# Input projection of a Mamba block: the last block's z, the last token transposes and half of the squares of x change places

## The chip, the cores and the metric

The kernel runs on one core of a Trainium2 chip. The metric is the device time of one execution in microseconds; a run's profile is one more execution, and its span goes from the first to the last instruction. PE is TensorE, ACT is ScalarE, DVE is VectorE, POOL is GpSimd, SP issues the DMAs.

## The reference

A decoder layer on 2 x 1024 tokens of width 256: a Mamba mixer with an MLP, cross attention to 77 tokens, a feed-forward layer, each followed by a layer norm. The change lies in the mixer's input projection and at the head of its scan:

```python
h = rmsnorm(hidden_states, norm_w)
zxbcdt = einsum('bld,ed->ble', h, in_proj_w)
z, xBC, dt = split(zxbcdt, [D_INNER, D_INNER + CONV_DIM])   # 512 | 768 | 8
xBC = silu(causal_conv4(xBC, conv_w) + conv_b)
x, Bm, Cm = split(xBC, [D_INNER, D_INNER + D_STATE])        # 512 | 128 | 128
dt = softplus(dt + dt_bias)
dA = exp(dt * -exp(A_log))
# h = h * dA_t + dt_t * B_t x_t ; y_t = h C_t   over l
y = (ys + D * x) * silu(z)
return einsum('ble,de->bld', rmsnorm(y, ssm_norm_w), out_proj_w)
```

## The kernel before

Every engine has its program written out by hand, and semaphores tie them together; each engine works strictly in the order of its program. The 2048 tokens are 16 tiles of 128, in four blocks (i = 0 to 3) of four tiles. All matrix products are made of two parts, high and low, in three passes each.

For each block PE fills six channel tiles of the convolution, in pairs into two PSUM banks (`fill_conv(i, m)`, six matmuls of 512 columns), and z with dt for each token tile (`fill_z(i, t)`, twelve matmuls of 264 or 256 columns into banks 0 and 1, which all z fills share; one begins when ACT has drained the one before). Between them it transposes the convolved channels back to tokens (`to_tokens(f, i)`, four transposes each), fills the gram matrix, and transposes the next block's x (`transpose_input`).

ACT takes the last tap of each channel tile from PSUM (`start_conv`, in twos `start_pair`), DVE adds the other three taps of both tiles of a pair (`convolve(i, pair)`, six operations behind a small one for the halo of three tokens), and ACT applies silu (`silu(i, m)`). For blocks 1 and 3 the halo comes from the block before by way of POOL (`sum_halo`). A pair's banks are filled anew only when the convolution before the last is through.

The rms norm of x begins with squares on ACT (`square_x(k)`: four tiles of block k with their sums). POOL waits for the four sums of a block, makes the rstd (`rms_x`) and the normed block (`norm_x`), and after block 2's `norm_x(2)` the low part of the output weights (L615), then `sum_halo(1)` and `rms_x(3)`.

When all 16 z tiles are drained, POOL makes softplus of dt out of small dependent steps (`softplus`): three ahead of `dt_abs`, for which ACT's exponential (into `sp_u`) waits; DVE's `ratio()` (three operations) waits for that; the rest of POOL's steps wait for ratio. Its end, `log_decay_ready`, lets PE make the products with `pick` (into `pairs_filled`) and with the three selecting matrices (`edges_filled`). ACT copies the first into `a_pairs`, POOL spreads the decays of one step from it (`spread_decay`), PE makes the first decay product (`decay_filled`) and ACT exponentiates it for DVE. `keep_warm(0, 5)` are five matmuls whose result nobody reads, ahead of the wait for `log_decay_ready`. Exponentials and silu are in different tables of ACT, and the compiler puts a table load ahead of the first instruction that needs the other; the load itself waits for no semaphore, the instruction behind it does.

The scan then runs 16 steps of one tile each, both batches in turn.

Of the kernel before, what the change touches and what calls it, by code (L numbers as in the profile page):

```python
# [27 lines left out]
BLOCKS = TILES // BLOCK_TILES  # L28
# [104 lines left out]
def decoder_program(nc, d):  # L133
# [4 lines left out]
    ACT = mybir.ActivationFunctionType  # L138
# [3 lines left out]
    with ctx:  # L142
# [122 lines left out]
        sp_u = log_decay.rearrange("p t h -> p (t h)")  # L265
# [105 lines left out]
        class GatedMlp:  # L371
# [54 lines left out]
        PAIR_TAPS = 2 * (TAPS - 1)  # L426

        Z_ORDER = [(i, t) for i in range(BLOCKS - 2) for t in range(BLOCK_TILES)] \
            + [(2, 0), (2, 1), (3, 0), (2, 2), (2, 3), (3, 1), (3, 2), (3, 3)]

        def conv_bank(i, m):

# [368 lines left out]
        def _(act_e):  # L801
            def square_x(k):

                act_e.wait_ge(x_loaded[k], 16)
                for t in range(BLOCK_TILES * k, BLOCK_TILES * (k + 1)):
                    need(act_e, x_squared, t)
                    nc.scalar.activation(square_junk, stream[:, t, :], ACT.Square, accum_out=x_ss[:, t:t + 1]) \
                        .then_inc(x_squared, 1)
# [39 lines left out]
            def start_pair(i, pair):  # L848
                start_conv(i, 2 * pair), start_conv(i, 2 * pair + 1)

            def drain_z(i, t):

                act_e.wait_ge(z_filled, Z_ORDER.index((i, t)) + 1)
                if (i, t) == (2, 0):
                    act_e.wait_ge(win_low_ready, len(WIN_SPLITS))
                    act_e.wait_ge(wout_low_ready, 1)
                source = psum[:, 0:1024].rearrange("p (g c) -> p g c", g=2)[:, :, 0:HALF_Z]
                nc.scalar.activation(zs[:, BLOCK_TILES * i + t, :].rearrange("p (g c) -> p g c", g=2), source, ACT.Silu)
                nc.scalar.copy(dt[:, BLOCK_TILES * i + t, :], psum[:, HALF_Z:HALF_Z + SSM_HEADS]).then_inc(z_drained, 1)

            def silu(i, m):

                tiles = slice(BLOCK_TILES * i, BLOCK_TILES * (i + 1))
                act_e.wait_ge(taps_done, pair_end(i, m // 2) - 1 + m % 2)
                to = conv[:, m, :].rearrange("p (t s) -> p t s", s=P)
                to = cb[:, tiles, 0, :] if m == TILE_C else to
                nc.scalar.activation(to, conv[:, m, :].rearrange("p (t s) -> p t s", s=P), ACT.Silu) \
                    .then_inc(silu_done, 1)

            def drain_tokens(i, f):  # L870

                tiles = slice(BLOCK_TILES * i, BLOCK_TILES * (i + 1))
                fill = 0 if f == 0 else f + 1
                act_e.wait_ge(t_filled, 6 * i + fill + 1)
                to = cb[:, tiles, 1, :] if f == 0 else xtok[:, tiles, (f - 1) * P:f * P]
                nc.scalar.copy(to, bank(4 + fill % 2).rearrange("p (t s) -> p t s", s=P)).then_inc(t_drained, 1)
# [8 lines left out]
            for i in range(BLOCKS):  # L885
                if i:
                    silu(i - 1, 4), silu(i - 1, 5)
                start_pair(i, 0)
                if i == BLOCKS - 1:
                    drain_z(3, 2)  # L890
                if i:
                    drain_tokens(i - 1, 3), drain_tokens(i - 1, 4)
                if i < BLOCKS - 1:
                    drain_z(i, 0)
                    if i == 2:
                        split_input_high(3)
                    start_pair(i, 1)
                    silu(i, 0), silu(i, 1), drain_z(i, 1), drain_tokens(i, 0)
                    if i == 2:
                        drain_z(3, 0)  # L900
                    else:
                        split_input_high(i + 1)
                    silu(i, 2), silu(i, 3)
                    start_pair(i, 2)
                    drain_z(i, 2), drain_tokens(i, 1), drain_tokens(i, 2), drain_z(i, 3)
                    if i == 2:
                        drain_z(3, 1)
                    if i == 0:
                        square_x(2), square_x(3)
            i = BLOCKS - 1  # L910
            drain_z(3, 3), silu(i, 0), silu(i, 1)
            act_e.wait_ge(dt_abs, 1)
            nc.scalar.activation(sp_u, sp_u, ACT.Exp).then_inc(dt_exp, 1)
            start_pair(i, 1)
            drain_tokens(i, 0)
            act_e.wait_ge(con_loaded, 32)
            nc.scalar.copy(later_half, later_pair).then_inc(pairs_ready, 1)
            silu(i, 2), silu(i, 3)
            start_pair(i, 2)
            drain_tokens(i, 1), drain_tokens(i, 2), silu(i, 4)  # L920
            act_e.wait_ge(pairs_filled, 1)
            nc.scalar.copy(a_pairs, bank(3, 2 * TILES * SSM_HEADS).rearrange("p (u t h) -> p t u h", u=2, t=TILES)) \
                .then_inc(pairs_ready, 1)
            silu(i, 5)


            def weigh_input(n, b, tile):
# [203 lines left out]
        def _(dve):  # L1131
# [112 lines left out]
                nc.vector.tensor_tensor(sp_s, sp_s, sp_u, ALU.mult).then_inc(dt_ratio, 1)  # L1244

            i = BLOCKS - 1
            convolve(i, 0)
            ratio()
            convolve(i, 1)
            mask_gram(i)  # L1250
            convolve(i, 2)
# [25 lines left out]
            for c in steps(dve, 0, CHUNKS):  # L1277
                for b in range(BATCH):
                    n, tile = step_of(c, b)
                    last = step_of(c, 0) if b else step_of(c - 1, BATCH - 1)  # L1280
                    first = isinstance(n, int) and n == 0
# [284 lines left out]
        def _(pe):  # L1566
# [118 lines left out]
            keep_warm(7, 2)  # L1685
            for i in range(BLOCKS):
                pe.wait_ge(hT_split, KD * i + KD)
                fill_conv(i, 0), fill_conv(i, 1)
                if i == BLOCKS - 1:
                    fill_z(3, 2)  # L1690
                if i:
                    to_tokens(3, i - 1), to_tokens(4, i - 1)
                fill_z(*((i, 0) if i < BLOCKS - 1 else (3, 3)))
                if i == 2:
                    transpose_input(3)
                fill_conv(i, 2), fill_conv(i, 3)
                if i < BLOCKS - 1:
                    fill_z(i, 1)
                to_tokens(0, i), fill_gram(i)
                if i < 2:  # L1700
                    transpose_input(i + 1)
                elif i == 2:
                    fill_z(3, 0)
                fill_conv(i, 4), fill_conv(i, 5)
                if i < BLOCKS - 1:
                    fill_z(i, 2)
                to_tokens(1, i), to_tokens(2, i)
                if i < BLOCKS - 1:
                    fill_z(i, 3)
                if i == 1:  # L1710
                    fill_kv()
                if i == 2:
                    fill_z(3, 1)
# [15 lines left out]
                last = nc.tensor.matmul(bank(2)[:, at:at + TILES * SSM_HEADS], select,  # L1729
                                        log_decay.rearrange("p t h -> p (t h)"), start=True, stop=True)  # L1730
            last.then_inc(edges_filled, 1)
            to_tokens(3, BLOCKS - 1), to_tokens(4, BLOCKS - 1)
            pe.wait_ge(pairs_ready, 2)
            pe.wait_ge(wout_low_ready, 1)

# [14 lines left out]
            for c in steps(pe, 0, CHUNKS):  # L1750
                for b in range(BATCH):
                    n, tile = step_of(c, b)
                    first = isinstance(n, int) and n == 0

                    pe.wait_ge(a_upper_ready, n + 1)
                    need(pe, mask_ready, n)
                    whole = a_step[:, 0, :].unsqueeze(2).broadcast_to([P, SSM_HEADS, HALF])
                    product(bank(0), [(later_half[:, 0, :], a_upper[:, 0])])
                    product(bank(1), [(later_half[:, 0, :], whole), (later_half[:, 1, :], a_upper[:, 1])]) \
                        .then_inc(decay_filled, 1)  # L1760

                    pe.wait_ge(cb_copied, n + 1)
                    pe.wait_ge(state_zeroed, 1)
                    need(pe, state_ready, n - 1)
                    need(pe, y_decayed, n)
                    product(bank(3), [(cb_step[:, b, 0, :], state[:, b].rearrange("p h e -> p (h e)"))]) \
                        .then_inc(inter_filled, 1)
                    if not first:
                        transpose_gated(n - 1)

                        pe.wait_ge(xw_ready, n)
                        need(pe, state_ready, n - 1)
                        product(bank(5), [(cb_step[:, 1 - b, 1, :], xw.rearrange("p h e -> p (h e)"))]) \
                            .then_inc(gain_filled, 1)

                    if first:
                        pe.wait_ge(t_drained, 5 * BLOCKS)
                    pe.wait_ge(mask_ready, n + 1)
                    pe.wait_ge(xdt_ready, n + 1)
                    need(pe, y_summed, n)  # L1780
                    for h in range(SSM_HEADS):
                        last = nc.tensor.matmul(bank(4)[:, h * HEAD_DIM:(h + 1) * HEAD_DIM], decay[:, h, :], xdt[b][:, h, :],  # L1782
                                                start=True, stop=True)
                    last.then_inc(intra_filled, 1)
                    if not first:
                        project_gated(n - 1)
# [315 lines left out]
```

## Time and profile before

| | us |
|---|---|
| median of 3 runs | 559.96 (557.9 to 562.16) |
| the profiled execution | 560.84 |
| its span | 559.1 |

The projection fills the first 112 us of the span, the scan follows until about 216, then the MLP, attention and the feed-forward layer. The page gives each engine's busy time over the whole span, and the chain that ended last; a timeline gives an engine's instructions in order, with the idle time ahead of one and what ended it. Matmul ends in the trace are modelled, and successive ones overlap, so starts are compared with starts where a length matters.

### The profile page before, as it was taken

The numbers are of one execution on the slowest core, as the hardware profiler recorded it, in microseconds if no ns is written. First come the engines' busy times: TensorE is split into PE (matmuls) and PEld (weight loads), VectorE is DVE, ScalarE is ACT, GpSimd is POOL, SyncE is SP. The second block draws the span as 40 slices with busy tenths as digits, with TensorE's granted clock in tenths as the row PEclk, the third lists the DMA queues.
The fourth block names the chain that finished last, engine by engine and source line by source line (L and its number), as shares of the span: only waits on it lengthen the run. The fifth ranks groups of instructions, "written<-read, shape, count | busy, mean of one in ns | idle before, by whom it ended". The sixth has DMA issues, their size and how long they took to land.

```text
span 559.1 us, 9363 instructions
## 1 busy us (share of the span) xinstructions
PE 513.2 (92%) x3160; PEld 440.4 (79%) x3160; DVE 370.0 (66%) x748; ACT 299.0 (53%) x650; POOL 214.4 (38%) x233
## 2 busy tenths in 40 slices
PE   6989999699999996999999996999999989999994
PEld 5878788477777675788889885999899778898983
DVE  4739765578877888666764779788778354646333
ACT  4877458776777776553341666657555251414130
POOL 1442023777767765435241543000800033424250
PEclk9889999999999997899999998999799999999997
DMA  8100420200000005100000000000000000101011
GB/s 307 55 2 2 47 51 2 104 2 0 0 0 0 0 0 206 58 1 0 2 1 0 2 1 1 1 1 0 2 2 1 1 1 1 39 1 38 1 38 39
DMA packets 12319, 14.12 MB, mean 25 GB/s; under 512 B 5498, under 2 KB 10362, under 8 KB 12026
## 3 DMA queue, kind: packets, MB, share of 16 engines
q1 hardware_dynamic: 12282, 13.64, 7.8%
q8 instruction: 22, 0.36, 0.3%
q14 instruction: 15, 0.12, 0.1%
HBM read 10.74 MB, written 2.26 MB: 23 GB/s over the span
## 4 chain that ended last, share of the span: by engine, by line
PE 72%; DVE 13%; ACT 7%; issue 3%; POOL 2%; DMA 1%; DVEq 0%; SPq 0%; POOLq 0%; ACTq 0%
PE psum L1570 51%; PE psum L1910 6%; PE psum L1782 6%; DVE work L1292 3%; PE psum L1897 3%; ACT psum L966 3%; DVE q_pairs L1452 2%; DVE work L1209 2%; DMA wide<-in_win 1%; PE psum L1611 1%; DVE stream L1382 1%; PE psum L1796 1%; POOL act_low L745 1%; DVE late L1475 1%; PE psum L1598 1%
## 5 line engine op out<-in xcount | busy, mean ns | idle before, releaser
L745 POOL TENSOR_TENSOR act_low<-late,act_high 128x512 fp32r<-128x512 f32 x44 | 56.9, 1293 | 71.4 <-ACT act_high L1020 71.4
L1012 ACT ACTIVATE late<-psum 128x512 f32<-128x512 f32 (+1 forms) x48 | 28.6, 596 | 81.5 <-PE psum L1570 81.5
L1396 DVE TENSOR_TENSOR late<-late,psum 128x512 f32<-128x512 f32 x44 | 30.0, 685 | 43.3 <-PE psum L1570 40.2
L1209 DVE SCALAR_TENSOR_TENSOR work<-psum,vec,work 128x509 f32<-128x509 f32 (+2 forms) x72 | 48.2, 738 | 0.0
L1020 ACT CAST act_high<-late 128x512 fp32r<-128x512 f32 (+1 forms) x48 | 29.5, 614 | 31.2 <-PE psum L1570 23.8
L1782 PEld LDWEIGHTS psum<-work 128*128 128x128 f32 x256 | 29.8, 191 | 18.9 <-DVE work L1292 17.0
L1910 PEld LDWEIGHTS psum<-values,probT 128*128 128x128 f32 (+1 forms) x320 | 37.7, 195 | 3.5 <-ACT probT L1091 3.3
L1910 PE MATMUL psum<-values,probT 128*128 128x51 f32 (+2 forms) x320 | 39.5, 281 | 0.5 <-ACT probT L1091 0.5
L1367 DVE TENSOR_TENSOR late<-psum,stream 128x256 f32<-128x256 f32 x32 | 13.4, 422 | 39.6 <-PE psum L1570 32.9
L1098 ACT ACTIVATE prob<-prob 128x616 f32<-128x616 f32 x32 | 23.0, 718 | 31.0 <-DVE prob L1479 31.0
L558 POOL TENSOR_SCALAR block_in_rstd<-cross_mean_var 128x4 f32<-128x4 f32 x4 | 0.8, 193 | 99.5 <-DVE cross_mean_var L1513 99.4
L1570 PE MATMUL psum<-hT_high,ffn_gu_high 128*128 128x512 f32 x96 | 37.8, 394 | 0.5 <-DVE stream L1503 0.5
L1570 PE MATMUL psum<-hT_high,mlp_gu_high 128*128 128x512 f32 x88 | 35.9, 408 | 1.9 <-DVE hT_low L1184 1.4
L1570 PE MATMUL psum<-hT_high,ffn_gu_low 128*128 128x512 f32 x96 | 37.5, 390 | 0.0
L1570 PE MATMUL psum<-hT_low,ffn_gu_high 128*128 128x512 f32 x96 | 37.4, 390 | 0.0
L1782 PE MATMUL psum<-work 128*128 128x64 f32 x256 | 31.9, 278 | 5.8 <-DVE work L1292 4.7
L1570 PE MATMUL psum<-work 128*128 128x512 f32 (+2 forms) x86 | 35.5, 515 | 1.8 <-ACT work L964 1.0
L1570 PE MATMUL psum<-hT_high,mlp_gu_low 128*128 128x512 f32 x88 | 35.4, 402 | 0.0
L1570 PE MATMUL psum<-hT_low,mlp_gu_high 128*128 128x512 f32 x88 | 35.3, 401 | 0.0
L1475 DVE TENSOR_REDUCE late<-psum 128x8 f32<-128x616 f32 x32 | 25.4, 794 | 12.9 <-PE psum L1570 12.8
L1292 DVE TENSOR_TENSOR work<-psum,wide 128x1024 f32<-128x1024 f32 x16 | 19.6, 1225 | 18.8 <-ACT psum L966 18.8
L933 ACT ACTIVATE work<-wide,dt 128x64 f32 (+1 forms) x120 | 30.1, 336 | 0.0
(230 smaller groups left out, 1584.4 us busy)
## 6 DMA issues: line engine op xcount, KB each, us to landing
stream<-in_x SPq DMA_DIRECT2D x4, 512.0 KB, 9.7
out<-late SPq DMA_DIRECT2D x4, 512.0 KB, 2.9
ffn_gu<-in_ffn_gu SPq DMA_DIRECT2D x1, 1536.0 KB, 8.4
mlp_gu<-in_mlp_gu SPq DMA_DIRECT2D x1, 1408.0 KB, 6.2
wide<-in_win SPq DMA_DIRECT2D x1, 768.0 KB, 7.5
mlp_down<-in_mlp_down SPq DMA_DIRECT2D x1, 768.0 KB, 4.2
ffn_down<-in_ffn_down SPq DMA_DIRECT2D x1, 768.0 KB, 10.7
keys<-keys SPq DMA_DIRECT2D x4, 154.0 KB
```

The lines of the kernel that those rows point to most:

```text
L745: nc.gpsimd.tensor_tensor(act_low[:, m, :], act[:, m % 2, :], act_high[:, m, :].bitcast(f32), ALU.subtract).then_inc(p.act_ready, 1)
L933: weighed = nc.scalar.mul(xdt[b][:, h, :], xtok[:, tile, h * HEAD_DIM:(h + 1) * HEAD_DIM], dt[:, tile, h:h + 1])
L1012: nc.scalar.activation(silu_gate[0:rows, m % 2, :], bank(2 + 2 * (m % 2))[0:rows], ACT.Silu) \
L1020: nc.scalar.copy(act_high[0:rows, m, :], act[0:rows, m % 2, :]).then_inc(p.act_high_ready, 1)
L1098: nc.scalar.activation(prob[:, n % 2, heads, :], prob[:, n % 2, heads, :], ACT.Exp, scale=float(HD) ** -0.5) \
L1209: nc.vector.scalar_tensor_tensor(conv[:, m + u, shift:], psum[:, at + 512 * u:at + 512 * u + BLOCK - shift], conv_w[:, conv_place[m + u], ...
L1292: nc.vector.tensor_tensor(decay.rearrange("p h (u t) -> p u h t", u=2), decay_psum, gram[:, tile, :].rearrange("p (u t) -> p u t", u=2).un ...
L1396: nc.vector.tensor_tensor(act[:, m % 2, :], silu_gate[:, m % 2, :], bank(3 + 2 * (m % 2)), ALU.mult) \
L1475: nc.vector.tensor_reduce(top, scores, AX.X, ALU.max).then_inc(max_ready, 1)
L1570: last = nc.tensor.matmul(out, lhsT, rhs, start=k == 0, stop=k == len(pairs) - 1)
L1782: last = nc.tensor.matmul(bank(4)[:, h * HEAD_DIM:(h + 1) * HEAD_DIM], decay[:, h, :], xdt[b][:, h, :], start=True, stop=True)
L1910: last = nc.tensor.matmul(bank(6)[:, at:at + count * VW], probT[0:rows, j, :], values[b][0:rows, j, 0:count, :].rearrange("p h e -> p (h e)"),
```

## The change

Three moves, all in the order of programs; no operation is added or taken away.

Of the last block's four z fills, `fill_z(3, 2)` goes from block 3 into block 2, between the fills of its last pair, and `fill_z(3, 3)` to the head of block 3, ahead of its first convolution pair. ACT drains them in the same places, and the exponential of softplus moves up with them, to stand ahead of block 3's first `start_pair`; the first two silus of block 3 go behind `start_pair(3, 1)`. On DVE `ratio()` goes ahead of block 3's first convolution.

The last two `to_tokens` go behind the first decay product on PE. The copy `a_pairs` on ACT goes ahead of the last two silus.

`square_x(3)` goes from behind block 0 to behind block 1's `drain_tokens(0, 4)`.

```diff
-            + [(2, 0), (2, 1), (3, 0), (2, 2), (2, 3), (3, 1), (3, 2), (3, 3)]
+            + [(2, 0), (2, 1), (3, 0), (3, 2), (2, 2), (2, 3), (3, 1), (3, 3)]
...
             for i in range(BLOCKS):
                 if i:
                     silu(i - 1, 4), silu(i - 1, 5)
+                if i == BLOCKS - 1:
+                    drain_z(3, 3)
+                    act_e.wait_ge(dt_abs, 1)
+                    nc.scalar.activation(sp_u, sp_u, ACT.Exp).then_inc(dt_exp, 1)
                 start_pair(i, 0)
-                if i == BLOCKS - 1:
-                    drain_z(3, 2)
                 if i:
                     drain_tokens(i - 1, 3), drain_tokens(i - 1, 4)
+                if i == 1:
+                    square_x(3)
...
-                    start_pair(i, 2)
+                    start_conv(i, 4)
+                    if i == 2:
+                        drain_z(3, 2)
+                    start_conv(i, 5)
...
                     if i == 0:
-                        square_x(2), square_x(3)
+                        square_x(2)
             i = BLOCKS - 1
-            drain_z(3, 3), silu(i, 0), silu(i, 1)
-            act_e.wait_ge(dt_abs, 1)
-            nc.scalar.activation(sp_u, sp_u, ACT.Exp).then_inc(dt_exp, 1)
             start_pair(i, 1)
+            silu(i, 0), silu(i, 1)
             drain_tokens(i, 0)
...
-            drain_tokens(i, 1), drain_tokens(i, 2), silu(i, 4)
+            drain_tokens(i, 1), drain_tokens(i, 2)
             act_e.wait_ge(pairs_filled, 1)
             nc.scalar.copy(a_pairs, ...).then_inc(pairs_ready, 1)
-            silu(i, 5)
+            silu(i, 4), silu(i, 5)
...
             i = BLOCKS - 1
+            ratio()
             convolve(i, 0)
-            ratio()
             convolve(i, 1)
...
             for i in range(BLOCKS):
                 pe.wait_ge(hT_split, KD * i + KD)
+                if i == BLOCKS - 1:
+                    fill_z(3, 3)
                 fill_conv(i, 0), fill_conv(i, 1)
-                if i == BLOCKS - 1:
-                    fill_z(3, 2)
                 if i:
                     to_tokens(3, i - 1), to_tokens(4, i - 1)
-                fill_z(*((i, 0) if i < BLOCKS - 1 else (3, 3)))
+                if i < BLOCKS - 1:
+                    fill_z(i, 0)
...
-                fill_conv(i, 4), fill_conv(i, 5)
+                fill_conv(i, 4)
+                if i == 2:
+                    fill_z(3, 2)
+                fill_conv(i, 5)
...
             last.then_inc(edges_filled, 1)
-            to_tokens(3, BLOCKS - 1), to_tokens(4, BLOCKS - 1)
...
                         .then_inc(decay_filled, 1)
 
+                    if first:
+                        to_tokens(3, BLOCKS - 1), to_tokens(4, BLOCKS - 1)
```

ACT at the turn from block 2 to block 3, before: L858 and L859 drain a z tile, L867 is silu, L844 the last tap, L876 a drain of tokens, L913 the exponential of softplus. From the silus of block 2's last pair on:

```order
L867 ACTIVATE work<-work 128x512 x2
L844 ACTIVATE work<-psum,vec 128x512 x2
L858 ACTIVATE wide<-psum 128x512
L859 COPY dt<-psum 128x8
L876 COPY wide<-psum 128x4x128 x2
L858 ACTIVATE wide<-psum 128x512
L859 COPY dt<-psum 128x8
L867 ACTIVATE work<-work 128x512
L867 ACTIVATE wide<-work 128x4x128
L913 ACT_TABLE_LOAD
L913 ACTIVATE work<-work 128x128
L844 ACTIVATE work<-psum,vec 128x512 x2
```

The same place now (the exponential is L891 there):

```order
L867 ACTIVATE work<-work 128x512 x2
L858 ACTIVATE wide<-psum 128x512
L859 COPY dt<-psum 128x8
L891 ACT_TABLE_LOAD
L891 ACTIVATE work<-work 128x128
L844 ACTIVATE work<-psum,vec 128x512 x2
L876 COPY wide<-psum 128x4x128 x2
L844 ACTIVATE work<-psum,vec 128x512 x2
L867 ACT_TABLE_LOAD
L867 ACTIVATE work<-work 128x512
L867 ACTIVATE wide<-work 128x4x128
```

One z drain, the table load and the exponential stand ahead of the block's first taps, and both taps' pairs stand ahead of its first silus, with the second table load between.

ACT at the end of block 0 and the head of block 1, before: L807 are the squares, L867 the silus of block 0's last pair.

```order
L807 ACTIVATE work,x_ss<-stream 128x256 x8
L867 ACTIVATE work<-work 128x512 x2
L844 ACTIVATE work<-psum,vec 128x512 x2
L876 COPY wide<-psum 128x4x128 x2
L858 ACTIVATE wide<-psum 128x512
```

The same place now:

```order
L807 ACTIVATE work,x_ss<-stream 128x256 x4
L867 ACTIVATE work<-work 128x512 x2
L844 ACTIVATE work<-psum,vec 128x512 x2
L876 COPY wide<-psum 128x4x128 x2
L807 ACTIVATE work,x_ss<-stream 128x256 x4
L858 ACTIVATE wide<-psum 128x512
```

Four of the eight squares went behind the silus, the first taps and the drains, ahead of a drain of z.

## Rows read from the trace of the kernel before

**Rows 1.** The page: the chain's shares of the span by engine.

```profile
PE 72%; DVE 13%; ACT 7%; issue 3%; POOL 2%; DMA 1%; DVEq 0%; SPq 0%; POOLq 0%; ACTq 0%
```

**Rows 2.** The chain in order of time, block 1: start, us, what.

```profile
34.93 0.19 POOL x_rstd L558
...
41.68 0.23 POOL work L598
...
45.51 0.64 ACT work L867
```

**Rows 3.** ACT's timeline, 32 to 38: start, us, instruction, [idle before, releaser].

```profile
34.93 0.42 ACT L807 ACTIVATE work<-stream 128x256 f32<-128x256 f32 x1
...
36.97 1.13 ACT L867 ACTIVATE work<-work 128x512 f32<-128x512 f32 x2
```

**Rows 4.** PE's timeline, 37 to 47.

```profile
37.63 1.79 PE L1611 MATMUL psum<-con,work 128*128 128x128 f32 x8 [2.73 <-ACT work L867]
39.07 0.57 PE L1570 MATMUL psum<-win_high,x_second 128*128 128x264 f32 x1
...
41.59 0.62 PE L1570 MATMUL psum<-x_second,win_high 128*128 128x512 f32 x2
...
46.20 0.66 PE L1611 MATMUL psum<-con,work 128*128 128x128 f32 x4 [0.23 <-ACT work L867]
```

**Rows 5.** Windows of 1 us: length, busy per engine, then granted clock, DMA share, GB/s.

```profile
38.00:39.00 1.00, 1.00 (x7) 1.00 (x6) 0.00 (x0) 1.00 (x3) 1.00 (x2) 0.50 0.00 0
100.00:101.00 1.00, 0.97 (x8) 0.81 (x7) 0.05 (x1) 1.00 (x3) 0.83 (x3) 1.00 0.93 394
```

**Rows 6.** PE's timeline: a wait in block 3.

```profile
99.51 1.32 PE L1611 MATMUL psum<-con,work 128*128 128x128 f32 x8 [2.10 <-ACT work L867]
```

**Rows 7.** PE's timeline, 73 to 83.

```profile
73.04 0.37 PE L1570 MATMUL psum<-win_high,x_second 128*128 128x264 f32 x1
...
74.57 0.63 PE L1570 MATMUL psum<-parts,win_high 128*128 128x512 f32 x2
...
75.95 0.62 PE L1570 MATMUL psum<-parts,win_high 128*128 128x512 f32 x2
...
82.14 0.39 PE L1570 MATMUL psum<-win_high,x_second 128*128 128x264 f32 x1 [0.74 <-ACT dt L859]
```

**Rows 8.** The chain in order of time, from block 2 to the scan.

```profile
78.94 0.87 PE psum L1611 x8
...
95.36 0.15 DVE work L1200
...
106.41 1.28 ACT L953
```

**Rows 9.** ACT's timeline, 90 to 110.

```profile
92.26 1.28 ACT L913 ACT_TABLE_LOAD   x1
...
93.77 1.43 ACT L844 ACTIVATE work<-psum,vec 128x512 f32<-128x512 f32 x2
...
109.33 1.04 ACT L966 ACTIVATE psum<-psum 128x1024 f32<-128x1024 f32 x1
```

**Rows 10.** DVE's timeline, 87 to 94.

```profile
87.54 4.03 DVE L1209 SCALAR_TENSOR_TENSOR work<-psum,vec,work 128x509 f32<-128x509 f32 x6
93.90 0.23 DVE L1240 TENSOR_SCALAR work<-work 128x128 f32<-128x128 f32 x1 [2.33 <-ACT work L913]
```

**Rows 11.** POOL's timeline, softplus.

```profile
91.27 0.44 POOL L642 TENSOR_TENSOR dt<-dt,vec 128x128 f32<-128x128 f32 x1 [10.93 <-ACT dt L859]
...
92.54 0.46 POOL L644 TENSOR_TENSOR work<-dt,work 128x128 f32<-128x128 f32 x1
...
103.78 0.46 POOL L661 TENSOR_TENSOR hs<-work,hs 128x128 f32<-128x128 f32 x1
```

**Rows 12.** PE's timeline, 100 to 108.

```profile
100.67 2.32 PE L1680 MATMUL psum<-work 128*128 128x256 f32 x10
...
107.63 0.47 PE L1570 MATMUL psum<-parts,later_half 128*128 128x512 f32 x1 [0.53 <-POOL parts L674]
```

## The prediction

> **What bounds the kernel now.** The chain that ended last is 72% TensorE (PE) [rows 1], so what counts is which wait ends last at the few places where PE stands still. I read three of them, first in the chain in order of time, then in each engine's timeline.
>
> Place one is block 1 of the projection. The chain leaves PE there [rows 2]: POOL takes up the rstd of block 2 at 34.93 us, works through its queue to the last addition of the convolution's halo sum at 41.68, VectorE (DVE) takes that sum over into the convolution, ScalarE (ACT) can form the first silu of block 1 at 45.51, and PE goes on with the transposes of tokens at 46.20, having waited 0.23 us [rows 4]. The cause of the start at 34.93 is the last square of block 2's x, not of block 3's: the rows of the squares of block 3 run on ACT from 34.93 to 36.97 [rows 3], beside POOL's work. They hold up the silus of block 0 and with them PE, which stood still for 2.73 us before 37.63 [rows 4].
>
> Place two is the start of block 3. DVE finished its first convolution near 91.6 (six taps of 4.03 us in all from 87.54, behind a small operation for the halo) and then stood until 93.90 for ratio [rows 10]. Ratio waited for the exponential on ACT, which waited for two silus behind the last z and a table load from 92.26 to 93.54 [rows 9].
>
> Place three is the scan's first step. From the start of block 3's second convolution at 95.36 the chain runs on without a free stretch, through the third convolution to the table load for the exponential of the edges at 106.41 [rows 8], then that exponential, the drains of the last tokens and, at 109.33, the first exponential of the decays [rows 9]. POOL's softplus ends at 104.24 (103.78 plus 0.46) [rows 11], and it releases PE's pair products, whose result lets POOL spread the decays and PE make the first decay product at 107.63 [rows 12]. That is a second chain of nearly the same length, but it is not the one that ends last.
>
> **The squares.** Four squares, 2.04 us from the first of them to the silu behind (34.93 to 36.97) [rows 3], leave ACT's queue ahead of the silus and stand behind two drains instead. PE takes up its transposes at 37.63 less 2.04, at 35.6. What it then does until it meets the silu of block 1 took from 37.63 to about 45.97, 8.3 us [rows 4]. Of this a part ran at a granted clock of 0.50, the lower level of 1.2 GHz, [rows 5], where the transposes of 37.63 to 39.07 took 1.44 us, and the z fill of 39.07 to 41.59 took 2.52; the same z fill takes 1.53 at the full clock (73.04 to 74.57) [rows 7], and eight transposes 0.87 (78.94) [rows 8]. The slow clock cost 1.5 us there. Begun after an idle time of under 0.8 us, I expect the stretch at full clock: 6.8 us, so PE is done by 42.4, perhaps 42.8, because a drain of z now queues behind the squares on ACT. And there it has to wait for the same silu as before: POOL's row at 34.93 hangs on the squares of block 2, which don't move, and all of POOL's queue behind it keeps its times. The squares of block 3 are ready at about 40.5, before POOL asks for them behind the halo sum. So nothing is gained at 46.20, and PE's idle time moves from 34.9 to 37.6, where POOL's chain covers what follows, to about 3.3 us just ahead of 46.20, where PE is itself the bound for the next ten microseconds. The price is the clock. After 2.73 us of waiting it fell to 0.50 (38 to 39), after 2.10 us ahead of 99.51 it did not (100 to 101: 1.00) [rows 4, 5, 6]. A fall behind 46.20 costs about what it cost behind 37.63, 1.5 us, now on the path; no fall costs 0. Nearest is the 2.73 us wait, so I take a fall as the more likely.
>
> The Trainium skill (TensorE: Matmul & The Clock Gate, HAM oscillation) warns of idle gaps that let the clock drop, but its practical rule concerns longer gaps than the two waits in question; by that rule neither would cost the clock, and the sum would be the one of the first rival below. The trace disagrees with it where 2.73 us were enough.
>
> **z of the last block.** One z fill of 1.53 us moves from block 3 between the two last fills of block 2, where another engine's drain of it is covered by a fill of 1.38 us (74.57 to 75.95) [rows 7]. The other stands at the head of block 3, directly behind a z fill, on the same two PSUM banks, so it waits for the drain: 0.74 us idle, as ahead of 82.14 now [rows 7]; between the starts of such fills lie some 2.4 us. The fill of z(3,1) begins at 82.14 plus 1.53, 83.67; z(3,3) at 86.1, against about 88.8 now (82.14 plus two fills of 1.53, two convolution fills of 1.38 and eight transposes of 0.9). It is 2.7 earlier. Softplus begins at 91.27 less 2.7, 88.6, and its third operation, which ACT's exponential needs, ends at 90.3 (93.00 now) [rows 11]. The two new waits in ACT's queue: the table load of 1.28 us [rows 9] is in by 89.8, the exponential stands until 90.3 for POOL and ends at 90.7. Queued behind it are the first taps of block 3's first convolution, which PE has filled by 90.4; the pair takes 1.43 us [rows 9], until 92.1. Ratio on DVE takes 1.46 us (93.90 to 95.36) [rows 8, 10], from 90.7 to 92.2. So the first convolution begins at 92.2 rather than 87.5, takes 4.1, and the second follows at once, at 96.3 rather than 95.36: **0.9 us later**. The 2.4 us that DVE stood before ratio are gone, but the whole convolution now lies behind it.
>
> From there the steps are those of today: 11.05 us to the table load [rows 8], and 2.92 from it to the first exponential of the decays [rows 8, 9]. Softplus ends 3.4 us earlier, near 100.9 (2.7 from z, the rest because ratio does not wait for silus), and this gain ends at PE, which cannot leave its transposes and its five warming matmuls (2.32 us) [rows 12] before about 104.3. So the chain through the decays is no earlier than 107.5.
>
> The table load has another price in the Trainium skill (ScalarE: Activation LUTs, What ACT_TABLE_LOAD costs): about 2.7 us with a drain of the engine. The row here shows 1.28 us, with the exponential right behind. By the page's price ACT would be free for the exponential at 91.3, and the convolution would be another microsecond late.
>
> ACT's second load, for silu, follows the pair of the second convolution, at 94.9. So the first silu of block 3 is done only near 96.8, while PE has nothing left from 94.1. That is a new idle time of 2.7 us, as long as the one that lost the clock [rows 4]. Behind it stand transposes, the gram matrix and two convolution fills. At full clock they are ready 0.4 us before ACT wants them; at half clock they cost up to 1.5 less 0.4, **1.1 us**; the lower bound is 0.
>
> **The transposes of the last tokens.** Eight of them, 0.9 us, stand behind the first decay product instead of ahead of it. ACT drains them behind the edges, at about 109.0 in the new schedule; the decay product, about 107.5 to 108.5, and the first four transposes end near then. Hidden up to 0.1 to 0.2 us; with the a_pairs copy no longer between two silus giving back 0.1. I count 0.1. If the decay product were late by its whole length of 0.9, that would be the cost.
>
> **Sum.** 0.9 and 0.1 for the scan's start, and one fall of the clock out of two places, 1.5 or 1.1, taken as 1.3: 2.3 us. The profiled execution took 560.84 us, 559.1 in the span, 1.74 around it; so 563.1 against itself. It lies 0.9 above the median of the runs shown (559.96); against that the forecast is **562.3 us**. Everything behind the scan's first step only shifts.
>
> **Rivals.** (1) No fall of the clock: both waits pass as the 2.10 us did. Then 1.0 us remains, 561.0. For it: one wait of such length kept the clock; against: one of 2.73 lost it. (2) Both fall: 1.0, 1.5 and 1.1 make 3.6, 563.6. For it: both are at least as long as the wait that lost the clock. (3) **Faster than before**: the halo sum in block 1 is not what PE waits for, and the 2.04 us are kept. It decides at one point: POOL's sum must end by 39.6 rather than 41.9, for instance if POOL's queue runs faster without ACT's squares beside it. Then 1.0 less 2.04, 558.9. Against it are the rows: POOL's queue from 34.93 to 41.91 is unbroken and depends on no square that moves [rows 2]. (4) The change doesn't do what it says, in so far as z is drained sooner and nobody gains: that is my forecast's own case at the scan, not a separate one. The opposite case is that softplus is the bound there after all. PE's warming matmuls end at 102.99 now [rows 12], 1.25 us ahead of softplus, so the pair products could move up by that much: 558.7. Against it the chain names DVE and ACT throughout [rows 8].
>
> **How the numbers follow.** One fall 0.40, none 0.20, both 0.25, rival (3) 0.07, softplus as the bound 0.08. The range reaches from rival (3) to both falls, with the 2.2 us by which single runs of the kernel before lie off their median: 558.3 to 566.0. About 1%, 5.6 us, is what a measurement of this kernel can tell from no change; no case reaches it without a run at the edge: slower by over 1% 0.04, faster by over 1% 0.02, within it 0.94.
>
> **What would show it.** Right: the silu that PE waits for in block 1 still starts near 45.5, PE stands over 2.5 us ahead of it and none, or under 1 us, near 35; the third operation of softplus ends near 90.3; the first convolution of block 3 starts near 92 and the second near 96.3; softplus ends near 101 and PE is not waiting for it; the first exponential of the decays starts near 110.3, 1 us later than now, or 1.3 to 2.6 more with the clock's falls, which the windows around 47 and 97 to 101 show as 0.50. Wrong: a halo sum that ends before 41, a first convolution before 91.3 (then the scan starts no later than now), a scan that starts before 109.3.

## The result and the profile after

| | before | after |
|---|---|---|
| median of 11 runs each, us | 559.25 | 564.38 |
| ratio, 95% interval | | 1.0091 [1.0072, 1.0109] |
| profiled execution, us | 560.84 | 566.40 |
| its span, us | 559.1 | 564.7 |

The change made the kernel slower by 5.1 us. A repetition on another chip gave 564.58 us in four runs beside 558.38, 1.011 [1.0084, 1.0136].

The chain's shares by engine are to the digit those of [rows 1], although the span is 5.6 us longer; the loss is to be found place by place.

**Block 1.** PE's timeline of the changed kernel (start, us, instruction, idle time ahead and releaser), to be laid beside [rows 4]:

```profile
35.43 1.18 PE L1616 MATMUL psum<-con,work 128*128 128x128 f32 x8 [0.52 <-ACT work L867]
...
46.29 0.66 PE L1616 MATMUL psum<-con,work 128*128 128x128 f32 x4 [3.76 <-ACT work L867]
46.94 1.36 PE L1658 MATMUL psum<-wide,work 128*128 128x128 f32 x8
...
61.46 0.81 PE L1575 MATMUL psum<-parts,win_high 128*128 128x512 f32 x2
```

and the chain at that place, answering to [rows 2]:

```profile
34.94 0.19 POOL x_rstd L558
...
41.77 0.23 POOL work L598
...
45.60 0.64 ACT work L867
```

PE starts 2.2 us sooner, runs out of work, and meets the same silu at the same time, 46.29 against 46.20: the wait went from 2.73 and 0.23 us to 0.52 and 3.76. Block 2's first fill, at 59.81 us before, starts at 61.46.

**Block 3.** POOL's, ACT's and DVE's timelines, to be laid beside [rows 11], [rows 9] and [rows 10]:

```profile
90.20 0.44 POOL L642 TENSOR_TENSOR dt<-dt,vec 128x128 f32<-128x128 f32 x1 [7.05 <-ACT dt L859]
...
91.47 0.46 POOL L644 TENSOR_TENSOR work<-dt,work 128x128 f32<-128x128 f32 x1
...
102.23 0.46 POOL L661 TENSOR_TENSOR hs<-work,hs 128x128 f32<-128x128 f32 x1
```

```profile
90.15 1.28 ACT L891 ACT_TABLE_LOAD   x1
91.97 0.31 ACT L891 ACTIVATE work<-work 128x128 f32<-128x128 f32 x1 [0.54 <-POOL work L644]
92.19 1.44 ACT L844 ACTIVATE work<-psum,vec 128x512 f32<-128x512 f32 x2
...
96.70 1.28 ACT L867 ACT_TABLE_LOAD   x1
98.00 0.63 ACT L867 ACTIVATE work<-work 128x512 f32<-128x512 f32 x1
```

```profile
92.31 0.23 DVE L1245 TENSOR_SCALAR work<-work 128x128 f32<-128x128 f32 x1 [6.75 <-ACT work L891]
...
93.77 0.16 DVE L1205 TENSOR_TENSOR work<-work 128x6 f32<-128x6 f32 x1
...
97.78 0.36 DVE L1205 TENSOR_TENSOR work<-work 128x6 f32<-128x6 f32 x1
...
105.47 0.17 DVE L1205 TENSOR_TENSOR work<-work 128x6 f32<-128x6 f32 x1 [2.79 <-ACT work L844]
```

Ratio no longer waits for silus; the first convolution starts at 93.77, the second at 97.78 (95.36 before), the third at 105.47 (101.49 before).

**The scan's head.** PE's timeline before, the two waits that follow those of [rows 12]:

```profile
109.51 1.13 PE L1570 MATMUL psum<-work 128*128 128x512 f32 x2 [0.96 <-ACT work L964]
111.73 1.97 PE L1782 MATMUL psum<-work 128*128 128x64 f32 x16 [1.09 <-issue]
```

PE's timeline of the changed kernel, answering to these and to [rows 6, 12], and ACT's exponentials of the decays:

```profile
98.68 0.89 PE L1616 MATMUL psum<-con,work 128*128 128x128 f32 x4 [2.81 <-ACT work L867]
...
110.60 0.47 PE L1575 MATMUL psum<-parts,later_half 128*128 128x512 f32 x1 [1.38 <-POOL parts L674]
...
113.42 1.12 PE L1575 MATMUL psum<-work 128*128 128x512 f32 x2 [1.03 <-ACT work L969]
115.64 3.30 PE L1792 MATMUL psum<-work 128*128 128x64 f32 x16 [1.10 <-issue]
```

```profile
111.99 1.07 ACT L876 COPY wide<-psum 128x512 f32<-128x512 f32 x2
...
113.26 1.03 ACT L971 ACTIVATE psum<-psum 128x1024 f32<-128x1024 f32 x1
...
120.36 1.01 ACT L971 ACTIVATE psum<-psum 128x1024 f32<-128x1024 f32 x1 [3.87 <-PE psum L1575]
```

The windows (busy time by engine, then granted clock, DMA share, GB/s) show the lower level, 1.2 GHz, behind each of the three places where PE waited:

```profile
48.00:49.00 1.00, 1.00 (x7) 1.00 (x7) 1.00 (x3) 0.00 (x0) 0.00 (x0) 0.50 0.00 0
...
100.00:101.00 1.00, 1.00 (x8) 1.00 (x6) 1.00 (x3) 0.50 (x2) 0.85 (x2) 0.50 0.00 0
...
117.00:118.00 1.00, 1.00 (x7) 1.00 (x7) 0.00 (x0) 0.00 (x0) 0.92 (x2) 0.50 0.00 0
```

Such a stretch at 0.50 is called a fall of the clock here. In the kernel before, the clock was 1.00 at the matching places; its own fall, at 38 [rows 5], lay under POOL's chain.

**Where the time went.** Two profiles can start up to 2.6 us apart for reasons ahead of the change. In four of the 14 profiles, of either order, ACT's first split of the input weights waits some 1.7 us longer for their load (it starts at 9.83 us before, at 8.00 in e1); in two of these four, before and after, the clock falls at 14 us too, worth another 0.8. So from here times are counted from DVE's addition of block 1's halo, the end of POOL's chain: 42.00 before, 42.09 after. Counted from there, before: the third addition of that kind (block 1's third convolution) 10.53, the second of block 3 53.36, the first exponential of the decays 67.33, the third 78.97. After: 12.15, 55.69, 71.17 and 85.62. So 1.62 us are lost in block 1, 2.22 more between there and the scan, 2.81 more between the first and the third exponential (14.45 instead of 11.64); from then on the steps are equal. The rest of the span is 1.18 us shorter, a part that the change does not touch: before has a fall of the clock at 399 to 406 us there, after has none at that place. Of the 14 profiles six have that fall, and their rest is 438.1 to 439.4 us; that of the other eight is 436.4 to 437.0. 0.09 + 1.62 + 2.22 + 2.81 - 1.18 = 5.56, the difference of the spans.

### The profile page after: what moved, and what is told of

It reads as the page before. It is cut to its first block, busy times and chain, and to the rows that moved or that the text cites. A ratio compares the mean times of both kernels' runs of the same rounds, so it can differ in the third digit from the quotient of the medians.

```text
span 564.7 us, 9362 instructions
## 1 busy us (share of the span) xinstructions
PE 516.1 (91%) x3160; PEld 442.5 (78%) x3160; DVE 371.6 (66%) x748; ACT 299.1 (53%) x650; POOL 214.4 (38%) x233
## 4 chain that ended last, share of the span: by engine, by line
PE 72%; DVE 13%; ACT 7%; issue 3%; POOL 2%; DMA 1%; DVEq 0%; SPq 0%; POOLq 0%; ACTq 0%
PE psum L1575 52%; PE psum L1920 6%; PE psum L1792 6%; DVE work L1297 3%; ACT psum L971 3%; PE psum L1907 2%; DVE q_pairs L1457 2%; DMA wide<-in_win 1%; PE psum L1616 1%; DVE stream L1387 1%; DVE work L1214 1%; DVE late L1480 1%; PE psum L1658 1%; PE psum L1806 1%; POOL act_low L745 1%
## 5 line engine op out<-in xcount | busy, mean ns | idle before, releaser
L1792 PEld LDWEIGHTS psum<-work 128*128 128x128 f32 x256 | 31.1, 198 | 18.7 <-DVE work L1297 16.3
L1792 PE MATMUL psum<-work 128*128 128x64 f32 x256 | 33.2, 285 | 5.8 <-DVE work L1297 4.7
```

## The experiments

All are edits of one of the two kernels. Times are medians of ten or twelve runs (e11: four); ratios are taken over the runs and differ by up to 0.2% from the quotients of these medians. A profile is one execution. Since the clock falls in some executions and not in others, what a stage costs is read from profiles, and the ratios say which versions lose. "Fillers" are matmuls whose result nobody reads; two of them take 1.03 us.

**The squares alone** (e1): before, with the diff's two lines on `square_x(3)`.

> Only the squares of block 3 move, all else as before. Theory 1 (the clock): PE stands still for more than 3 us ahead of 46.3, the granted clock falls to 0.50 behind it, and the kernel is 1.6 us slower than before (ratio 1.003). Theory 2 (the order of the last block makes the loss, the clock is paid beside other waits): PE's idle time moves, the time stays as before (ratio 1.000).

560.88 us beside 559.45, 1.0025 [0.9999, 1.0051]. PE's timeline and two windows:

```profile
43.62 1.12 PE L1613 MATMUL psum<-con,work 128*128 128x128 f32 x4 [3.75 <-ACT work L867]
```

```profile
44.00:45.00 1.00, 1.00 (x7) 1.00 (x6) 1.00 (x3) 0.99 (x4) 0.00 (x0) 0.50 0.00 0
...
48.00:49.00 1.00, 1.00 (x4) 0.81 (x4) 0.84 (x2) 0.82 (x2) 0.71 (x1) 0.50 0.00 0
```

The third halo addition stands at 13.04, 2.51 us late, and the first exponential at 69.97, 2.64 late. In the profile the squares' move has no gain and costs what the clock takes; the interval of the ratio just reaches 1.

**z, exponential, ratio and silus alone** (e2): the diff without the lines on `square_x(3)` and on the last two `to_tokens`.

> Only the moves around z, the exponential, ratio and the silus of block 3; squares and last transposes as before. Theory 1: 1.0 us from the later second convolution and 1.3 from a fall of the clock behind 97, 2.3 in all (ratio 1.004), 5.1 if the clock also falls at the head of the scan. Theory 2: nearly the whole loss of 5.1 us (ratio 1.009), without a fall at the head of the scan.

562.02 us, 1.004 [1.0011, 1.007]. The clock fell behind the wait of 2.81 us in block 3, and again at the scan's head:

```profile
97.00:98.00 1.00, 1.00 (x6) 0.90 (x5) 1.00 (x3) 0.09 (x1) 0.87 (x2) 0.50 0.00 0
114.00:115.00 1.00, 1.00 (x7) 1.00 (x6) 0.00 (x0) 0.00 (x0) 0.92 (x2) 0.50 0.00 0
```

From first to third exponential 14.47 us. The third exponential is 5.88 us late against before, the median only 2.6 us. The old order's fall in block 1 was not free here. Behind the same wait of 2.73 us the windows stand at 0.50 from 35 to 41 us (before: 38 to 41), and the second halo addition, which had no wait before, waits for a tap; the third is at 11.34, 0.81 us late:

```profile
44.00 0.17 DVE L1203 TENSOR_TENSOR work<-work 128x6 f32<-128x6 f32 x1 [0.47 <-ACT work L844]
```

At the head the transposes of the last tokens stand in their old place, so it can lose its clock without their move.

**The transposes of the last tokens alone** (e3).

```diff
             last.then_inc(edges_filled, 1)
-            to_tokens(3, BLOCKS - 1), to_tokens(4, BLOCKS - 1)
...
+                    if first:
+                        to_tokens(3, BLOCKS - 1), to_tokens(4, BLOCKS - 1)
```

> Only the last token transposes go behind the first decay product. Theory 1: 0 to 0.5 us slower (ratio 1.000 to 1.001), as ACT drains them a little later. A third theory, that they alone open the waits in which the clock falls at the head of the scan: 2.8 us slower (ratio 1.005), granted clock 0.50 near 113 to 120.

560.25 us, 1.0027 [0.9998, 1.0055]. The third convolution of block 3 is where it was (59.50, before 59.49), and the first exponential 0.97 us late, because ACT now stands for the transposes:

```profile
105.28 0.49 ACT L953 ACTIVATE work<-psum 128x384 f32<-128x384 f32 x1
106.49 1.07 ACT L876 COPY wide<-psum 128x512 f32<-128x512 f32 x2 [0.72 <-PE psum L1611]
```

In the whole change this wait is absent (the row at 111.99 above has none): softplus ends sooner there against the convolutions, so the decay product and the transposes are through in time. The three single ratios add to 1.0092, the whole is 1.0091; the intervals of e1 and e3 reach 1, and the falls of the clock don't come in the same number in each, so this is no proof of independence.

**The whole change with PE kept busy in its waits** (e4): seven fillers ahead of block 1's first `to_tokens`, five at that place in block 3, two ahead and two behind the first step's product with the state.

```diff
+                if i in (1, BLOCKS - 1):
+                    pe.wait_ge(t_drained, 5 * i - 1)
+                    stay_warm(4, 7 if i == 1 else 5)
...
+                    if first:
+                        pe.wait_ge(taps_done, pair_end(BLOCKS - 1, 2))
+                        stay_warm(7, 2)
...
                     if first:
+                        stay_warm(7, 2)
                         pe.wait_ge(t_drained, 5 * BLOCKS)
```

> The changed kernel with matmuls whose result nobody reads in PE's waits: seven ahead of block 1's transposes, five ahead of block 3's, two and two in the first scan step. Theory 1: no granted clock of 0.50 between 45 and 125; the loss shrinks from 5.1 to 1.0 us (ratio 1.002), the part of the later convolution. Theory 2: the loss stays near 5 us (ratio 1.009).

558.17 us, 0.9977 [0.9953, 1.0]. The waits are short and the clock stays at the upper level, 2.4 GHz, at all three places:

```profile
43.82 0.66 PE L1616 MATMUL psum<-con,work 128*128 128x128 f32 x4 [0.72 <-ACT work L867]
...
94.65 0.66 PE L1616 MATMUL psum<-con,work 128*128 128x128 f32 x4 [0.65 <-ACT work L867]
...
110.20 1.97 PE L1804 MATMUL psum<-work 128*128 128x64 f32 x16 [0.23 <-issue]
```

```profile
46.00:47.00 1.00, 1.00 (x8) 0.92 (x7) 1.00 (x2) 0.89 (x2) 0.34 (x1) 1.00 0.06 16
...
98.00:99.00 1.00, 1.00 (x6) 0.74 (x5) 0.65 (x2) 0.98 (x3) 0.58 (x2) 1.00 0.00 0
111.00:112.00 1.00, 1.00 (x12) 1.00 (x11) 0.00 (x0) 0.05 (x1) 1.00 (x1) 1.00 0.08 16
```

The first exponential stands at 68.17 and the third at 79.81: 0.84 us later than before, which is the price of the new order without the clock. The fillers add work, and with them 5.81 of the 6.65 us at the third exponential are gone together with the falls; so all but the order's price is the clock's. The ratio lies below both expectations, and below what the trace leaves of the loss; the runs don't show why.

**Squares alone, seven fillers in block 1's wait** (e5).

> Only the squares move, and seven matmuls whose result nobody reads stand in PE's wait ahead of block 1's transposes. Theory 1 (the squares cost the clock and nothing else): no granted clock of 0.50 between 40 and 52, the 1.4 us of the squares alone are gone, ratio to the kernel before 0.999 to 1.000. Rival: the moved squares cost something on ACT (a drain of z waits behind them), ratio stays near 1.0025.

559.26 us beside 559.85, 0.999 [0.9966, 1.0014]; no fall in block 1, the third halo addition at 10.52; so in this profile the squares cost the clock and nothing else. But two windows show that the clock also falls in the old order of block 3 and the scan's head:

```profile
100.00:101.00 1.00, 1.00 (x5) 0.81 (x4) 0.34 (x2) 1.00 (x3) 0.84 (x3) 0.50 0.97 394
...
114.00:115.00 1.00, 1.00 (x3) 0.44 (x2) 0.61 (x1) 0.89 (x1) 0.59 (x2) 0.50 0.00 0
```

The first lies behind the wait of 2.12 us that [rows 6] have with 2.10 and with a full clock in [rows 5]; e1 and e3 show a fall there too. It costs little (first exponential 67.47). The second makes 12.84 us of 11.64.

**The whole change, fillers at the scan's head only** (e6).

> The changed kernel with two and two matmuls whose result nobody reads in PE's two waits of the first scan step, nothing else. Theory 1: the fall of the clock at the head of the scan comes with the change in most executions, so 2 to 2.8 us of 5.1 go, ratio 1.004 to 1.006. Rival: the fall there was chance in one profile, ratio stays at 1.008 to 1.009.

560.84 us beside 559.85, 1.0007 [0.9984, 1.0029], less than either expectation. 11.60 us from the first exponential to the third. Block 1 fell, with the third halo addition at 11.81, 1.28 late; block 3, behind the same 2.81 us, did not:

```profile
45.00:46.00 1.00, 1.00 (x7) 1.00 (x6) 1.00 (x3) 0.48 (x1) 0.00 (x0) 0.50 0.11 25
96.00:97.00 1.00, 1.00 (x10) 0.90 (x9) 1.00 (x2) 0.78 (x3) 0.83 (x3) 1.00 0.00 0
```

**Before, with fillers in its own waits** (e7), five ahead of 37.6, four ahead of 99.5, two and two at the head: does the old order gain as much?

> The kernel before with such matmuls in its own waits: five ahead of 37.6, four ahead of 99.5, two and two in the first scan step. Theory 1: its falls at the first wait are covered by POOL's chain, so a gain of 0 to 1.5 us (ratio 0.997 to 1.000), and it is 0.8 us faster than the changed kernel with the same remedy (0.9977). Rival (the changed order is the better one once the clock is kept): it gains less than the changed kernel did, ratio 0.999 to 1.000.

559.20 us beside 559.85, 0.9993 [0.9968, 1.0018]; no fall ahead of 200 us, exponentials at 67.34 and 78.97, as before. The fall that [rows 5] show at 38 cost the old order nothing.

**Both orders with fillers also at the kernel's start** (e8, e9), five more in the warming matmuls ahead of the first fill.

> The order of before, with the filler matmuls ahead of the three waits (as in the run on before's order) and 12 more at the kernel's start, where the granted clock fell at about 14 us in some profiles and cost about 2.6 us there. Theory (the clock is all that differs between the two orders beside a price of about 0.8 us of the new order): no stretch at 0.50 ahead of 200 us, the halo addition of block 1 at about 39.5 us, the first exp of the decays 67.3 us and the third 79.0 us behind it; ratio 0.996 to 0.999. Rival (the start fall is not moved by these fillers): halo addition at 42.0 us in the profile, ratio as without them, 0.999 to 1.001.

> The changed kernel with the same fillers at the three waits and at the start. Theory: first exp of the decays 68.1 us and third 79.8 us behind the halo addition, so 0.8 us later than the run of the old order with the same fillers: its ratio 0.0015 above that run's, 0.997 to 1.000. Rival (with the clock kept the new order is the better one, as the single ratios 0.9977 and 0.9993 would have it): ratio 0.0015 below that run's, 0.994 to 0.997, with the decays' exp no later than there.

On one chip 559.22 and 559.48 us beside 559.72, 0.9994 [0.9976, 1.0013] and 0.9985 [0.9959, 1.0012]. Neither profile falls ahead of 200 us; exponentials at 67.37 and 79.01 in the old order, 68.15 and 79.75 in the new. The traces give the price of the new order again, 0.78 and 0.74 us. The ratios of neither pair (e4 and e7, e8 and e9) can tell the two orders apart, and neither version is shown to beat before; warming the start gained nothing that can be measured. The expectation's 2.6 us for a fall at the start was misread, as told above, most of it being a later load; both profiles have the early start, as have eight without these fillers. Its "12 more" at the start are the five named above.

**The whole change, fillers in blocks 1 and 3 but none at the head** (e10), **and the changed kernel again** (e11), on one chip.

> The changed kernel with fillers ahead of the waits of blocks 1 and 3 only, none at the scan's head. Theory (the head loses the clock by its own two waits of about 1 us): no stretch at 0.50 from 40 to 110 us, first exp of the decays 68.2 us behind the halo addition, then a fall at about 113 us and 13.0 to 14.5 us from the first exp to the third instead of 11.6; ratio 1.001 to 1.004. Rival (the head's fall only follows from the falls ahead of it): no fall there either, 11.6 us from the first exp to the third, ratio as with all fillers, 0.996 to 1.000.

> The changed kernel once more, on the chip of the run beside it. Theory (the loss is the clock's at three places): ratio 1.006 to 1.010, the profile again with stretches at 0.50 near 45, 97 and 114 us, third exp 84 to 86 us behind the halo addition. Rival (the first measurement caught more falls than is usual, the loss being nearer to what was forecast): ratio 1.002 to 1.005, with one of the three falls missing.

e10: 560.65 us beside 558.38, 1.0032 [1.0007, 1.0058]; no fall ahead of the head, first exponential 68.16, then

```profile
107.80 1.13 PE L1575 MATMUL psum<-work 128*128 128x512 f32 x2 [1.07 <-ACT work L969]
110.02 3.44 PE L1800 MATMUL psum<-work 128*128 128x64 f32 x16 [1.09 <-issue]
```

```profile
111.00:112.00 1.00, 1.00 (x7) 1.00 (x6) 0.00 (x0) 0.00 (x0) 0.92 (x2) 0.50 0.00 0
```

and 14.45 us to the third. The rival is out: the head loses its clock without any fall ahead of it.

e11, the ratio of 1.011 told above: first exponential 69.40, third 83.82. Block 1 and the head fell again, block 3 did not, behind the same wait:

```profile
97.54 0.66 PE L1616 MATMUL psum<-con,work 128*128 128x128 f32 x4 [2.81 <-ACT work L867]
```

```profile
46.00:47.00 1.00, 1.00 (x6) 1.00 (x5) 1.00 (x3) 1.00 (x4) 0.00 (x0) 0.50 0.03 8
...
99.00:100.00 1.00, 1.00 (x7) 0.83 (x7) 1.00 (x2) 0.12 (x1) 0.85 (x2) 1.00 0.00 0
116.00:117.00 1.00, 1.00 (x5) 0.81 (x5) 0.58 (x1) 0.00 (x0) 0.06 (x1) 0.50 0.00 0
```

One of three falls was missing, as the rival had it, yet the ratio did not shrink (it lies just above the theory's 1.006 to 1.010).

**e10 and two fillers ahead of the first decay product** (e12), in the wait that the moved transposes left open.

```diff
             last.then_inc(edges_filled, 1)
+            stay_warm(0, 2)
```

> The changed kernel with fillers ahead of the waits of blocks 1 and 3, as in the run without any at the scan's head, and two fillers (1.03 us) behind the edges' products alone: they fill the wait of 1.38 us ahead of the first decay product, which was 0.53 us as long as the transposes of the last tokens stood there, and leave the two waits of 1.07 and 1.09 us behind it, which the kernel before has too. Theory (the head loses the clock because the moved transposes left that wait open): no stretch at 0.50 from 40 to 200 us, 11.6 us from the first exp of the decays to the third, ratio 0.997 to 1.000. Rival (the two waits behind the decay product are enough by themselves here): a fall at about 110 us as without these fillers, 14.4 us from first to third, ratio 1.002 to 1.004.

560.29 us beside 558.57, 1.0013 [0.9984, 1.0043]. The wait is as short as before, 0.52, and the clock falls all the same, 14.43 us from first to third:

```profile
104.97 0.47 PE L1575 MATMUL psum<-parts,later_half 128*128 128x512 f32 x1 [0.52 <-POOL parts L674]
...
107.88 1.12 PE L1575 MATMUL psum<-work 128*128 128x512 f32 x2 [1.12 <-ACT work L969]
110.09 3.35 PE L1801 MATMUL psum<-work 128*128 128x64 f32 x16 [1.09 <-issue]
```

My theory of the head fell with this. Before has 0.53 [rows 12], 0.96 and 1.09 us at these places and no fall in its profile; the same lengths fall here.

## Why the prediction was right or wrong

The sign and most places were right; the size was not, 5.1 us instead of 2.3. The measured 564.38 lies above the forecast's dearest case, both falls with 563.6, and inside its range only by the 2.2 us that it adds for single runs. That it lies inside is luck: the third fall, which brought it there, was in no case. The ends of the range don't come out of their terms either: 558.9 less 2.2 and 563.6 plus 2.2 are 556.7 and 565.8.

**The squares.** Right in every start: PE's early begin at 35.4, the silu at 45.60, the wait moved ahead of 46.29. The wait was 3.76 instead of 3.3 us: PE was through at 42.53 (46.29 less 3.76), inside the forecast's 42.4 to 42.8, and the subtraction from 46.20 should have given 3.4 to 3.8.

**z and softplus.** Shifted by block 1's loss of 1.6 to 1.7 us, the trace gives the z fills at 83.6 and 86.1 (forecast 83.67 and 86.1), the end of softplus' third operation at 90.3 (90.3), the first convolution at 92.1 (92.2), the second at 96.1 (96.3), softplus' end at 101.0 (100.9). PE did not wait for it: the pair products at 107.50 follow the warming matmuls directly, as the prediction had it. The price of the table load was the row's 1.28 us, from 90.15 to 91.43; the exponential behind stood until 91.97 for POOL. Behind the second load, 96.70 to 97.98, the silu starts at 98.00. The Trainium skill (ScalarE: Activation LUTs, What ACT_TABLE_LOAD costs) has about 1283 ns for the load, as the rows here, and with a drain some 2.7 us in all; by that, as an estimate, the exponential would start no sooner than 92.85 and the silu no sooner than 99.4. The measurement decides.

**The transposes of the last tokens.** 0.1 us in this schedule fits: in e4 the second convolution of block 3 is 0.76 us late and the first exponential 0.84. No run takes the transposes alone out of this schedule. The other end, 0.9, fits e3's 0.97, where softplus ends no sooner than before.

**The schedule's price**, 0.9 + 0.1 = 1.0 us, measured 0.84 in e4 and some 0.75 between e8 and e9.

**"One fall of the clock out of two places, taken as 1.3".** This term failed, first in its number. Block 1's fall came in all four profiles that have the wait without fillers (the change twice, e1, e6) and cost 1.62, 1.29, 2.51 and 1.28 us, against 1.5. Block 3's came in two of four (the change and e2, not e6 and e11); in the profiled execution it cost 2.22 less 0.84, 1.38 us, where I had allowed 1.1. That a wait of 2.10 us "did not" lose the clock rested on one window of one execution [rows 5]; behind 2.12 us e1, e3 and e5 lost it.

**"Everything behind the scan's first step only shifts".** This failed too, and it is the largest error: a third fall at the scan's head, 2.81 us in the profiled execution, 2.78 in the second and 2.81 in e10. Neither the sum nor a rival had it. The waits there looked too short to matter, 1.38, 1.03 and 1.10 us. By the rule on long idle gaps in the Trainium skill (TensorE: Matmul & The Clock Gate, HAM oscillation) block 1's wait as measured, 3.76 us, loses the clock, and block 3's and the head's keep it. The traces agree in block 1 and disagree at the head, and in block 3 in two of four profiles.

**What is shown and what is open.** Shown: with fillers at the three places the loss is gone (1.0091 to 0.9977), at the head alone most of it (1.0007), in the blocks alone less (1.0032). On different chips these cannot be subtracted to a tenth of a per cent: the head's fillers are worth 2.8 us in the traces, and more in the ratios; in e6's profile block 3 kept its clock by chance, and the fall near 400 us that comes or not is worth over 1 us by itself. Open: why the head falls in the new order. It did in every profile of it without fillers at the head's last two waits (the change twice, e10, e12) and in e2, and in the old order in e5 alone, later and shorter; in before, e1 and e3 not, with e3's waits, 1.41, 1.03 and 1.09 us, as long as the change's. So the length of these waits does not decide by itself. Whether it is the time at which they come was not tried.

## What to carry to other kernels

Moving work away from in front of a wait makes another wait longer, and on PE a wait has a second price, the granted clock, paid by the work behind it: cost both, at every place where PE stands, short waits in a row included. A fall that lies under another engine's chain can be free, as the old order's in block 1 was in before and e3 (in e2, where it lasted longer, it cost 0.81 us), and the same fall ahead of a stretch that PE bounds is not; so ask of each idle time which side of the bound it lies on. One profile that kept its clock proves little; where a wait can't be avoided, matmuls that nobody reads are a cheap test of whether the clock is the cause.

## What was not expected of the hardware

Equal waits gave different clocks: behind 2.81 us in block 3 the granted clock was 0.50 in two profiles and 1.00 in two, behind 2.10 to 2.12 us 1.00 in one and 0.50 in three, and behind 3.75 us 0.50 in all four. Ahead of the first fill, behind 2.72 and 2.81 us the clock fell (before, after), behind 2.73 and 2.91 it did not (e5, e11). The Trainium skill (TensorE: Matmul & The Clock Gate, Part 1: The HAM clock gate) says that the monitor runs freely, so that a kernel meets it at a different phase from run to run; that fits block 3 and the first fill, and the head of the scan does not refute it, but no run here shows the phase. A fall also differed in length and price at one place: in block 1 it cost 1.62 us in the change, where the windows at 0.50 go from 48 to 51, and 2.51 in e1, where they go from 43 to 49.
